# First Toeplitz tile slid in two halves, first product in f32, second z product ahead of channel 1

**Profile.** The page is one execution under the profiler, slowest core; times in us unless marked ns, Lnnn a source line. Parts: engine busy times, 40 slices in busy tenths (PEclk is TensorE's granted clock), DMA queues, the critical chain, the costliest instruction groups (busy, mean ns, idle before and its releaser), DMA issues.

```text
span 936.6 us, 18917 instructions
## 1 busy us (share of the span) xinstructions
PE 924.2 (99%) x5318; PEld 811.9 (87%) x5318; DVE 742.2 (79%) x2195; ACT 682.8 (73%) x1154; POOL 694.4 (74%) x599
## 2 busy tenths in 40 slices
PE   8999999999999999999999999999999999999996
PEld 6888888888888888888888888888888888888885
DVE  5778778787888788788787787878887887887887
ACT  4547786787777777777777867877777777777786
POOL 3786787777877777877877877777777778778775
PEclk9999999999999999999999999999999999999998
DMA  7967999999999998999999999999999999999965
GB/s 245 349 170 224 246 262 262 286 261 271 272 260 236 286 291 266 254 283 245 279 282 217 286 299 250 263 288 250 280 272 244 272 258 278 289 244 263 266 178 202
DMA packets 91311, 244.10 MB, mean 261 GB/s; under 512 B 17056, under 2 KB 41504, under 8 KB 83104
## 3 DMA queue, kind: packets, MB, share of 16 engines
q1 hardware_dynamic: 73440, 235.34, 84.8%
q10 hardware_dynamic: 17856, 8.59, 8.8%
HBM read 176.53 MB, written 67.37 MB: 260 GB/s over the span
## 4 chain that ended last, share of the span: by engine, by line
PE 98%; DVE 1%; issue 0%; ACT 0%; POOL 0%; DVEq 0%; POOLq 0%
PE ps_c L783 37%; PE ps_u L783 33%; PE ps_z L783 28%; DVE z_sb L1001 0%; DVE z_sb L1164 0%; DVE z_sb L965 0%; DVE ul L1088 0%; ACT uh L595 0%; ACT z_sb L587 0%; DVE z_sb L978 0%; DVE z_sb L993 0%; DVE z_sb L973 0%; POOL rstd L445 0%; DVEq L157 0%; DVE toep L1004 0%
## 5 line engine op out<-in xcount | busy, mean ns | idle before, releaser
L496 POOL TENSOR_TENSOR zl<-z_sb,zh 128x1024 fp32r<-128x1024 f32 x127 | 305.4, 2404 | 135.8 <-ACT zh L638 135.8
L783 PE MATMUL ps_z<-uh,toep 128*128 128x512 f32 x768 | 257.7, 390 | 0.1
L684 ACT ACTIVATE out_sb<-z_sb,shift,gain 128x256 f32<-128x256 f32 x488 | 253.1, 591 | 4.4
L783 PE MATMUL ps_u<-toep,xh 128*128 128x256 f32 x1024 | 241.9, 317 | 1.3 <-DVE toep L1004 1.3
L595 ACT ACTIVATE uh<-ps_u 128x1024 fp32r<-128x1024 f32 x128 | 130.2, 1017 | 152.0 <-PE ps_z L783 150.8
L1061 DVE CUSTOM_DVE_ANT_0 products<-z_sb,ps_c 128x256 bf16<-128x256 f32 x504 | 181.5, 416 | 65.8 <-PE ps_c L783 65.5
L783 PE MATMUL ps_c<-zh,wh 128*128 128x512 f32 x504 | 202.8, 402 | 0.0
L1051 DVE SCALAR_TENSOR_TENSOR z_sb<-x_sb,par,ps_z 128x1024 f32<-128x1024 f32 x128 | 163.7, 1279 | 46.7 <-ACT out_sb L684 40.9
L1088 DVE TENSOR_TENSOR ul<-ps_u,uh 128x1024 fp32r<-128x1024 f32 x128 | 152.9, 1195 | 57.9 <-ACT uh L595 57.8
L783 PE MATMUL ps_c<-zh,wl 128*128 128x512 f32 x504 | 197.2, 391 | 0.0
L783 PE MATMUL ps_u<-toep_whole,xt_sb 128*128 128x128 f32 x1024 | 196.5, 273 | 0.0
(11 more groups left out here) (104 smaller groups left out, 928.9 us busy)
## 6 DMA issues: line engine op xcount, KB each, us to landing
xt_sb<-xt_in SPq DMA_DIRECT2D x64, 1024.0 KB, 10.5
x_sb<-x_in SPq DMA_DIRECT2D x128, 512.0 KB, 7.6
out<-out_sb SPq DMA_DIRECT2D x122, 512.0 KB, 6.2
w_sb<-wt_in SPq DMA_DIRECT2D x64, 256.0 KB, 5.6
toep_whole<-filters_padded SPq DMA_DIRECT2D x63, 256.0 KB, 7.2
everyone<-partition_moments ACTq DMA_DIRECT2D x61, 128.0 KB, 5.2
out<-z_sb SPq DMA_DIRECT2D x6, 256.0 KB, 2.7
out<-z_sb SPq DMA_DIRECT2D x2, 512.0 KB, 3.5
```

Of the source, the lines that this page charges most:

```text
L496: nc.gpsimd.tensor_tensor(low, z_sb[:, r, h], high.bitcast(F32), ALU.subtract)\
L684: last = nc.scalar.activation(to[:, k, b], z_sb[:, r, h, k, b], ACT.Identity, bias=shift[:, r, g:g + 1], scale=gain[:, r])
L783: return nc.tensor.matmul(o, a, b, start=start, stop=stop)
```

**Timings so far.**

| what | value |
|---|---|
| median of 3 runs | 938.78 us (938.49 to 938.9) |
| profiled execution, its own time | 938.39 us |
| its span in the profile | 936.6 us |
| TensorE matmul busy | 924.2 us, 99% |
| VectorE, ScalarE, GpSimd busy | 742.2, 682.8, 694.4 us |
| chain that ended last | TensorE 98% |

**Reference program.**

```python
h = jnp.sin(freq * (z @ w1 + b1)); h = jnp.sin(freq * (h @ w2 + b2)); h = jnp.sin(freq * (h @ w3 + b3))
hx, hy = h_x @ wo * decay, h_y @ wo * decay          # one filter of 256 taps for each channel
k = jnp.einsum('ijk,imk->ijmk', hx, hy)[0]           # outer product of the two filters
out = irfft2(rfft2(x) * rfft2(k) / fft_size)[..., :L, :L] + x * bias
scores = jnp.einsum('bpsd,bptd->bpst', out, out) / sqrt(D)
y = out + jnp.sum(scores * weights, axis=-1, keepdims=True)
result = (y - mean(y)) * rsqrt(var(y) + BN_EPS) * gamma + beta     # per channel
```

**Modification.** The tile of channel 0 that is slid in SBUF is built in a left half of 128 columns and then a right half, each with five predicated shifts of half the width. The first u product takes f32 operands as they are, without high and low parts, first all that needs the left half and then the rest. Two of the copies that seed the left half are put ahead of the filter multiplications on VectorE. The matmul that prepares the masks, and those that replicate the filter row, are reordered. ScalarE rounds the right tile (for u of pair 1) and handles channel 0's left tile later, behind u of pair 0 and x of pair 2. The z product of pair 1 writes the PSUM buffer of the c products and stands right behind the z product of pair 0, ahead of the u products of channel 1; the first c product waits until both z results are read. Filler matmuls ahead of the first product go from 10 to 6.

```diff
-WARM_FIRST, WARM_LAYER, WARM_TOEPLITZ = 4, 2, 10
+WARM_FIRST, WARM_LAYER, WARM_TOEPLITZ = 4, 2, 6
...
+        SLIDE = P + SLIDE_STEP - 1
+        slide = [early[1][:, i * SIDE:i * SIDE + SLIDE] for i in range(2)]
...
+        def z_bank(zs):
+            return ps_c if zs.static() and zs.number() == 1 else ps_z
...  ScalarE
                     if first_channel(st):
+                        act.wait_ge(xt_landed[0], 16)
                         high_x(st.trail(-1))
+                        act.wait_ge(first_s_ready, 2)
+                        nc.scalar.activation(toep[:, 0, 1, 0], toep_whole[:, 0, 1], ACT.Copy).then_inc(first_sh_ready, 1)
+                    if st.static() and st.number() == 2:
+                        high_left_toeplitz(Step(0, 0))
                     if not first_channel(st):
                         high_right_toeplitz(st)
...
-                    high_left_toeplitz(st.trail(LAG_T))
+                    if not first_channel(st):
+                        high_left_toeplitz(st.trail(LAG_T))
...
-            high_x(Step(0, 0))
-            act.wait_ge(rows_done, 4)
+            act.wait_ge(rows_done, 2)
...
+            act.wait_ge(row_whole, 2)
+            for i in range(4):
+                to, row = slide_right(i)
+                nc.scalar.activation(to, row, ACT.Copy).then_inc(slide_high, 1)
...  TensorE
+                if layer == 2:
+                    pe.wait_ge(rest_landed, 16)
+                    mm(ps_c[:, 1, 0, 0:SHIFTS], par[:, COL_BITS:COL_BITS + P], par[:, COL_BITS + P:COL_BITS + P + SHIFTS],
+                       True, True).then_inc(bits_ready, 1)
...
+                    if layer == 2 and i == 0:
+                        for copy in (1, 0):
+                            mm(ps_z[:, copy, 0, 0:P], column, hid[:, half], True, True).then_inc(rows_done, 1)
                     mm(ps_u[:, 0, i, 0, 0:P], par[:, col:col + P], hid[:, half], True, True)\
                         .then_inc(layer_done, 1)
                     if layer == 2:
-                        column = par[:, COL_WO + ORDER:COL_WO + ORDER + 1].broadcast_to([P, P])
-                        for copy in (1, 0):
-                            mm(ps_z[:, copy, 0, half], column, hid[:, half], True, True).then_inc(rows_done, 1)
+                        mm(whole_row[:, half], column, hid[:, half], True, True).then_inc(row_whole, 1)
...
+                if first_channel(us) and us.first_of_channel():
+                    pe.wait_ge(xt_landed[0], 16)
+                    for half in HALVES:
+                        pe.wait_ge(first_s_ready, 1 + half.start // P)
+                        for h, b, rows in places:
+                            last = mm(bank[:, h, b, half], xt_sb[:, 0, b, 0, rows], toep_whole[:, 0, 1, half],
+                                      half.start == b == 0, half.start == P and b == PAIR - 1)
+                            if half.start == 0:
+                                second_columns(h, b, rows, False, False)
...
                 if active(cs):
                     wait(pe, red_ready, cs, 0)
+                    if cs.static() and cs.number() == 0:
+                        pe.wait_ge(z_ready, 2)
                     product_c(cs, ps_c)
                 zs = st.trail(LAG_Z)
-                if active(zs):
+                if active(zs) and z_bank(zs) is ps_z:
                     product_y(zs)
+                    if zs.static() and zs.number() == 0:
+                        product_y(zs.trail(-1))
...  VectorE
+            dve.wait_ge(rows_done, 1)
+            dve.wait_ge(slide_clear, 1)
+            for i in range(2, 4):
+                to, row = slide_left(i)
+                nc.vector.tensor_copy(to, row).then_inc(slid, 1)
             for i in range(2):
                 dve.wait_ge(layer_done, 7 + i)
                 nc.vector.tensor_tensor(filt[:, P + P * i:P + P * (i + 1)], ps_u[:, 0, i, 0, 0:P],
...
+            def shift_by_bits(half, moved, count):
+                for i in range(SHIFTS):
+                    by = 2 ** (SHIFTS - 1 - i)
+                    width = P + by - 1
...
+                    nc.vector.copy_predicated(slide[half][:, 0:width], mask, slide[half][:, by:by + width])\
+                        .then_inc(moved, 1)
+                dve.wait_ge(moved, count + SHIFTS)
+                columns = HALVES[half]
+                nc.vector.tensor_tensor(toep_whole[:, 0, 1, columns], slide[half][:, 0:P],
+                                        par[:, COL_FIRST + columns.start:COL_FIRST + columns.stop], ALU.mult)\
+                    .then_inc(first_s_ready, 1)
```

More of the change, by code:

```diff
@@ L214, in build, with slide_left, slide_right @@
         filt = early[2][:, 0:PAD]
-        slide = early[1][:, 0:P + SIDE]
+        SLIDE_STEP = 2 ** SHIFTS
+        SLIDE = P + SLIDE_STEP - 1
+        slide = [early[1][:, i * SIDE:i * SIDE + SLIDE] for i in range(2)]
         arg, turns, part, hid = (early[3][:, i * SIDE:(i + 1) * SIDE] for i in range(4))
-        SLIDE_STEP = 2 ** SHIFTS
-        def slide_start(i):
+        def slide_left(i):
             part_of, start = slice(SLIDE_STEP * i, SLIDE_STEP * (i + 1)), P - 1 - SLIDE_STEP * i
-            width = min(SIDE, SIDE + SLIDE_STEP - 1 - start)
-            return slide[part_of, start:start + width], ps_z[part_of, i // 2, 0, 0:width]
+            return slide[0][part_of, start:SLIDE], ps_z[part_of, i // 2, 0, 0:SLIDE - start]
+        def slide_right(i):
+            part_of, start = slice(SLIDE_STEP * i, SLIDE_STEP * (i + 1)), 1 + SLIDE_STEP * i
+            return slide[1][part_of, :], whole_row[part_of, start:start + SLIDE]
         HALVES = [slice(P * i, P * (i + 1)) for i in range(2)]
@@ L228, in build @@
         ps_c = ps("ps_c", [P, BLOCKS, PAIR, SIDE])
+        whole_row = ps_u[:, 1, 0, 0, :]
+        def z_bank(zs):
+            return ps_c if zs.static() and zs.number() == 1 else ps_z
         ps_avg = ps_u[:, 1].rearrange("p k b w -> p k (b w)")
@@ L249, in build @@
         slide_low = sem("slide_low")
+        slide_high = sem("slide_high")
+        slid_right = sem("slid_right")
+        row_whole = sem("row_whole")
         slid = sem("slid")
@@ L429, in _ @@
             nc.gpsimd.memset(everyone[:, :, 2 * P:2 * P + 2], P * BN_EPS).then_inc(const_ready, 1)
-            nc.gpsimd.memset(slide[:, 0:P], 0.0).then_inc(slide_clear, 1)
+            nc.gpsimd.memset(slide[0][:, 0:P], 0.0).then_inc(slide_clear, 1)
             pool.wait_ge(const_ready, 4)
@@ L477, in low_toeplitz @@
                 if part == 1 and first_channel(ts):
-                    pool.wait_ge(first_s_ready, 1)
+                    pool.wait_ge(first_sh_ready, 1)
                 else:
@@ L484, in low_x @@
             def low_x(xs):
-                wait(pool, xh_ready, xs, 1)
+                wait(pool, xh_ready, xs, 0)
                 r, h = xs.ring(XR), xs.half()
@@ L537, in stage @@
                 if st.first_of_channel():
-                    low_x(st)
                     if first_channel(st):
                         low_x(st.trail(-1))
+                    else:
+                        low_x(st)
                     low_toeplitz(st, 1, th_right_ready, tl_right_ready)
@@ L744, in stage @@
                         high_w(ws)
-            high_x(Step(0, 0))
-            act.wait_ge(rows_done, 4)
+            act.wait_ge(rows_done, 2)
             act.wait_ge(slide_clear, 1)
             for i in range(2):
-                to, row = slide_start(i)
+                to, row = slide_left(i)
                 nc.scalar.activation(to, row, ACT.Copy).then_inc(slide_low, 1)
+            act.wait_ge(row_whole, 2)
+            for i in range(4):
+                to, row = slide_right(i)
+                nc.scalar.activation(to, row, ACT.Copy).then_inc(slide_high, 1)
             run_steps(act, PAIRS, 2 * UNROLL, END_STEPS, stage)
@@ L800, in _ @@
                 keep_warm(WARM_LAYER)
+                if layer == 2:
+                    pe.wait_ge(rest_landed, 16)
+                    mm(ps_c[:, 1, 0, 0:SHIFTS], par[:, COL_BITS:COL_BITS + P], par[:, COL_BITS + P:COL_BITS + P + SHIFTS],
+                       True, True).then_inc(bits_ready, 1)
+                    column = par[:, COL_WO + ORDER:COL_WO + ORDER + 1].broadcast_to([P, P])
                 for i, half in enumerate(HALVES):
                     pe.wait_ge(hid_ready, 2 * layer + 1 + i)
+                    if layer == 2 and i == 0:
+                        for copy in (1, 0):
+                            mm(ps_z[:, copy, 0, 0:P], column, hid[:, half], True, True).then_inc(rows_done, 1)
                     mm(ps_u[:, 0, i, 0, 0:P], par[:, col:col + P], hid[:, half], True, True)\
@@ L805, in _ @@
                     if layer == 2:
-                        column = par[:, COL_WO + ORDER:COL_WO + ORDER + 1].broadcast_to([P, P])
-                        for copy in (1, 0):
-                            mm(ps_z[:, copy, 0, half], column, hid[:, half], True, True).then_inc(rows_done, 1)
-            pe.wait_ge(rest_landed, 16)
```

(66 more changed lines are left out.)

**After the run.** Run time went up by 0.63%.

The changed kernel takes 945.11 us (942.68 to 946.23, six runs) against 938.90 us of the kernel before beside it: a ratio of 1.0063, 95% interval 1.0052 to 1.0073. It is slower by 6.2 us. The execution behind the profile took 942.83 us, and so lies at the lower end of its runs; they differ far more than those of the kernel before (938.49 to 938.99), and the experiments have to explain that too.

What follows compares the result with a forecast made beforehand. TensorE, busy throughout 30 to 100 us, was taken as the bound, so opening shifts move the end one for one; the early start becomes a wait, the c product comes 1.4 us later: 940.2 us, range 938.8 to 941.2.

Steps and rivals of the forecast that it cites:

- The early start: Opening, channel 0's left half: shifts at half width about 1.7 us, ready near 13.0 us, first product 1.6 us sooner.
- The f32 form: First u product with f32 operands: gives back part of the gain as extra TensorE work, about 0.5 us.
- The wait ahead of the second z product: Ahead of channel 1's u products: TensorE waits about 2 us for ul of pair 1; product starts near 23.4 us.
- The c product then starts near 30.1 us: First c product, behind the second z product and two u products (6.73 us together): starts 1.4 us later than before.
- The strongest way to the other side: Channel 1's Toeplitz tile lands 2 us or more sooner, TensorE runs straight through, about 938.0 us; no chance of its own.

**Why the prediction was wrong: one wait was not priced, and the clock was left out.**

The forecast was 940.2 us, slower by less than 0.2%, with a chance of 0.68 for a time within 0.2% of before. The kernel takes 945.1 us, 6.2 us slower (ratio 1.0063). The direction of the forecast came true, its size did not. The sum broke at the first c product.

- **The early start** was right. The first product was forecast near 13.0 us, and it starts at 13.12 us instead of 14.69. The f32 form was put at 0.5 us of extra work, with no row behind that number. The two u products of channel 0 end at 18.43 us instead of 19.70, so of the 1.57 us at their start 1.27 are left: a price of 0.3 us. A term that the forecast did not have, a wait of 0.43 us for the low part of channel 0's left tile, leaves 0.98 us at the first z product (18.86 against 19.84 us); it costs nothing in the end, since the next wait swallows it.
- **The wait ahead of the second z product** was right in cause and size. The change puts this product ahead of channel 1's u products. It was to start near 23.4 us, held by the low part of u of pair 1, which ScalarE rounds only behind a tile that a DMA releases. It starts at 23.33 us after a wait of 2.14 us; the tile is released at 20.17 us, before and after alike but for 0.14 us. With that rounding alone moved ahead of the tile, the second z product started at 21.14 us without a wait.
- **"The c product then starts near 30.1 us" is the step that failed.** TensorE was free at 30.31 us, but the c product started at 32.77 us. The second z product now fills the buffer of the c products, and the first of those must wait until VectorE has added it to x. The sum took TensorE's own queue and never asked where that addition stands in VectorE's: behind a subtraction that needs u of pair 2, and behind statistics, so it ends at 32.72 us. This term, 2.46 us, was left at zero. With the addition alone moved ahead, the wait was gone, the c product started at 30.44 us, and the kernel took 940.45 us, next to the forecast of 940.2. (In that run the addition itself waited for the load of x of pair 1, until 28.40 us, but was done before TensorE got there.)
- **The clock was left out.** Behind the second wait, the one ahead of the c product, TensorE's granted clock fell from 1.00 to 0.50 in two of three traces of the changed kernel, 944.83 and 944.63 us long; the third, 942.83 us, kept 1.00. The c product behind the wait, most of it at the lower clock, took 4.35 us in one of them, against 2.85 us: 1.5 us lost. That is a part of the gap between 942.8 us, which the two waits explain, and the median of 945.1. The runs near 946 us have a mean clock of 0.994 but no trace, so where they lost the rest stays open. Why the clock fell in some runs and not in others stays open too. The Trainium skill, "TensorE: Matmul & The Clock Gate", in "Part 1: The HAM clock gate", names two clock levels, 1.2 and 2.4 GHz; the trace agrees, with 0.50 and 1.00 in the stretches that hold no change.
- **The strongest way to the other side**, about 938.0 us if channel 1's tile landed 2 us sooner, did not come: the tile stayed where it was.

The main cause is the order of the second z product, with the buffer that it takes from the c products. With only these undone, and the half tiles, the f32 product and the fewer fillers kept, the kernel took 938.20 us against 938.84 before (ratio 0.9994, 0.9985 to 1.0004). So the order costs the whole loss: two waits of 2.1 and 2.5 us and, in two of three traces, a clock that falls behind the second. The early start by itself brings nothing that can be told from zero. In the trace with the old order the first product started 0.87 us sooner than before. Of that, 0.59 us were gone at the first z product, to the f32 form and the wait for channel 0's left tile, and the rest at channel 1's tile: u of pair 2 started at 21.96 us, right behind that tile's low part; before it started at 21.98.

Moving both the rounding and the addition ahead brought the new order level with before, 938.82 against 938.84 us, and no further. In its one trace, of the longest of ten runs (939.59 us), the load of x of pair 1 lands at 28.3 us, the addition waits for it, and the c product starts at 29.63 us, later than the 28.71 of before. How long that wait is in the median run is not shown.

**What to carry to other kernels.**

When a product moves to another buffer, price the release of that buffer too: follow the reader that frees it through its own engine's queue and its own loads, not just the producer's inputs. A gain at the start of a stage counts only up to the next arrival that did not move, here a tile by DMA at 20.2 us. Where a matmul-bound kernel gets a new wait of some 2.5 us, allow for more than the wait itself, and for runs that differ.

**What the hardware showed that was not expected.**

In three traces of the changed kernel, the granted clock held at 1.00 through a wait of 2.46 us ahead of the c product in one, and fell to 0.50 behind waits of 2.45 and 2.49 us in the others. With only one of its two waits left, the traced runs kept a clock of 1.00, but five of eight runs (wait ahead of the c product left) and four of ten (wait ahead of the second z product left) were some 1 to 2 us longer than the rest; no trace shows why. The ten runs with the second z product back in its old place and buffer, in whose trace TensorE's longest wait between 10 and 60 us is 0.4 us, lie within 0.8 us.
